# A two-layer decoder on eight cores, with and without TensorE products that nothing reads

## The edit

The table of these products is emptied; all else is as it was. The table listed 19 products, and the trace has them as 38 instructions: single ones at five places, six ahead of step `B0 nd`, six ahead of `F0 xT` and two ahead of `B1 tt.0`.

```diff
 IDLE_PE = """
-C1 k 1 | C0 fk 1 | A1 xT 1 | M0 e.9 1 | B0 nd 6 | F0 xT 6 | B1 tt.0 2 | F0 l.3 1
 """
```

## What the kernel has to compute

```python
x = _layernorm(x + _L0_attn_ref(x, L0_attn_w_qkv, ...), axis=-1)
x = _layernorm(x + _L0_xattn_ref(x, ctx_2048, ctx_2048), axis=-1)
x = _layernorm(x + _L0_ffn_ref(x, L0_ffn_sim_matrix, ...), axis=-1)
x = _layernorm(x + _L1_attn_ref(x, L1_attn_Wq, ...), axis=-1)
x = _layernorm(x + _L1_xattn_ref(x, ctx_2048, ctx_2048, ...), axis=-1)
x = _layernorm(x + _L1_ffn_ref(x, L1_ffn_Wg, ...), axis=-1)
```

## Baseline

| what | value |
|---|---|
| time, median of 3 runs | 179.24 us (178.67 to 200.43) |
| the profiled execution's own time | 179.05 us |
| its span, slowest core (core 6) | 177.3 us |
| spans of the 8 cores | 176.2 to 177.3 us |
| mean granted TensorE clock by core | 0.991 to 0.998 |
| PE busy | 166.0 us (94%) |
| VectorE busy | 116.7 us (66%) |
| ScalarE busy | 77.5 us (44%) |
| products of line 545 (38 instructions) | 275 ns each, median |
| PE's share of the chain that ended last | 69% |

### Profiler output for the unedited kernel

The page is one execution under the profiler, slowest core; times in us unless marked ns, Lnnn a source line. Parts: engine busy times, 40 slices in busy tenths (PEclk is TensorE's granted clock), DMA queues, the critical chain, the costliest instruction groups (busy, mean ns, idle before and its releaser), DMA issues.

```text
span 177.3 us, 3461 instructions; the slowest of 8 cores (176.2 to 177.3 us)
## 1 busy us (share of the span) xinstructions
PE 166.0 (94%) x1254; PEld 120.2 (68%) x1254; DVE 116.7 (66%) x310; ACT 77.5 (44%) x255; POOL 31.8 (18%) x52
## 2 busy tenths in 40 slices
PE   6989999999999999999899989989998999999990
PEld 3767778876666566545495665467896877889760
DVE  0759999883679954499518737876765457457642
ACT  0359698868142014100126760223796463635410
POOL 1505032712100101000100001020100545202811
PEclk9999999999999999999999999999999999999998
DMA  5899999999300069900000000000000000000000
GB/s 161 194 267 323 295 313 365 309 300 307 133 5 4 0 198 343 287 22 0 2 0 4 0 0 2 4 0 0 6 0 0 4 0 0 4 0 0 0 30 30
DMA packets 6512, 17.32 MB, mean 98 GB/s; under 512 B 480, under 2 KB 4832, under 8 KB 5856
## 3 DMA queue, kind: packets, MB, share of 16 engines
q1 hardware_dynamic: 6352, 16.84, 30.8%
q10 hardware_dynamic: 144, 0.26, 0.5%
HBM read 16.84 MB, written 0.26 MB: 96 GB/s over the span
## 4 chain that ended last, share of the span: by engine, by line
PE 69%; ACT 13%; DVE 11%; issue 3%; POOL 1%; DVEq 0%
PE ps L698 20%; PE ps L560 6%; PE ps L892 5%; PE ps L729 4%; PE ps L881 4%; PE ps L567 4%; PE ps L584 4%; ACT moe_sb L992 3%; PE ps L596 3%; PE ps L607 3%; PE ps L908 3%; PE ps L911 2%; ACT attn_room L992 2%; ACT ffn_sb L992 2%; PE ps L550 2%
## 5 line engine op out<-in xcount | busy, mean ns | idle before, releaser
L698 PE MATMUL ps<-moe_sb,attn_room 128*128 128x384 f32 x64 | 22.3, 490 | 0.0
L698 PE MATMUL ps<-moe_sb,m_room 128*128 128x384 f32 x64 | 22.0, 489 | 0.0
L698 PEld LDWEIGHTS ps<-moe_sb,attn_room 128*128 128x128 f32 x64 | 11.5, 190 | 7.8 <-issue 1.7
L698 PEld LDWEIGHTS ps<-moe_sb,m_room 128*128 128x128 f32 x64 | 11.6, 190 | 6.8 <-issue 0.2
L1373 DVE SCALAR_TENSOR_TENSOR m_room<-ps,m_sm,m_room 128x384 f32<-128x384 f32 x15 | 9.1, 610 | 2.3 <-PE ps L698 1.6
L983 ACT ACTIVATE b_room<-ps 128x256 f32<-128x256 f32 x4 | 1.6, 392 | 20.5 <-PE ps L550 20.5
L1373 DVE SCALAR_TENSOR_TENSOR attn_room<-ps,m_sm,attn_room 128x384 f32<-128x384 f32 x15 | 9.2, 612 | 1.0 <-PE ps L698 0.6
L992 ACT ACTIVATE attn_room<-ps,attn_room 128x128 f32<-128x128 f32 x32 | 8.9, 417 | 2.1 <-DVE attn_room L1244 2.1
L1142 POOL TENSOR_TENSOR b_rstd<-b_ve,neg_half 128x1 f32<-128x1 f32 x4 | 2.2, 550 | 41.4 <-DVE b_ve L1234 41.4
L1002 ACT ACTIVATE attn_room<-ps 128x512 f32<-128x512 f32 x16 | 9.1, 676 | 1.3 <-PE ps L596 1.1
L992 ACT ACTIVATE ffn_sb<-ps,ffn_sb 128x128 f32<-128x128 f32 x32 | 8.7, 401 | 1.7 <-DVE ffn_sb L1244 1.7
(11 more groups left out here) (348 smaller groups left out, 384.1 us busy)
## 6 DMA issues: line engine op xcount, KB each, us to landing
moe_sb<-in_moe_qkv SPq DMA_DIRECT2D x4, 1536.0 KB, 18.2
ffn_sb<-in_ffn SPq DMA_DIRECT2D x1, 3656.0 KB, 15.6
wmo<-in_moe_o SPq DMA_DIRECT2D x1, 2048.0 KB, 32.9
cross_sb<-in_cross SPq DMA_DIRECT2D x5, 256.0 KB, 14.4
attn_sb<-in_attn SPq DMA_DIRECT2D x1, 704.0 KB, 34.1
attn_sb<-in_attn SPq DMA_DIRECT2D x2, 256.0 KB, 3.9
attn_sb<-in_attn SPq DMA_DIRECT2D x1, 384.0 KB, 7.4
attn_sb<-in_attn ACTq DMA_DIRECT2D x1, 256.0 KB, 4.2
```

Of the source, the lines that this page charges most:

```text
L698: mm = nc.tensor.matmul(b[:, 0:3 * H0], M.xT[:, c, :], wmoe[:, g, c, j, :], start=(c == 0), stop=(c == KC - 1))
```

## A guess before measuring

The prediction took TensorE to wait for other engines where most products stand, with the slowest core setting the time. Clock falls, plus 2.3 us, less 0.6 for the singles, made plus 1.7: 180.8 us, range 178.0 to 184.0.

## Timing with the edit

The edit cost 2.4% of the run time.

Without the products the kernel takes 1.0245 times as long, 95% interval 1.0197 to 1.0294: 182.13 to 183.82 us in five executions, against 178.67 to 179.24 us in four of before. Executions of about 200 us, in which some cores show a mean granted clock near 0.85 with either kernel, are left out of this and of all that follows, though the median of all, 193.49 us, holds them. The profiled execution took 183.78 us.

What follows compares the result with a forecast made beforehand.

Steps and rivals of the forecast that it cites:

- The fourteen products in groups fill idle time: Ahead of B0's numerators, F0's transpose and B1's first turned probabilities: fourteen products fill TensorE's idle time; removal saves almost nothing directly.
- Two or three of the five single products count: Of five single products possibly in dense work, at about 0.3 us each, two or three count: minus 0.5 to 0.8 us.
- Two gaps of 2.1 us open: TensorE idles 2.1 us after B0's numerators, ending about 1.5 us earlier, before 119.18, and after F0's transpose, before 126.80.
- Gaps of this size let the clock fall on some cores: At the two 2.1 us gaps some of eight cores fall to 1.2 GHz, as about 1.7 us after core 0's work stopped.
- Each fall takes 1 to 2 us from the path: At the two gaps, each clock fall costs 1 to 2 us; a slow core may meet both: plus 2.3 us.
- The other side: At the two gaps, idle time is too short for the clock to fall; only dense singles count: 178.4 us.

## Afterwards

### Why the prediction came out as it did

The main cause is shown: with TensorE's waits left empty at two places, the one around `B0 nd`, the numerators of sequence 0 (six products), and the one around `F0 xT` and `B1 tt.0`, a transpose and the first turned probabilities (eight), its granted clock falls there from 2.4 to 1.2 GHz on some of the cores, and the metric is the slowest core. In the profiled execution the slowest core met two falls of 6.83 us each, and its distance from the first score products to the last product grew from 162.18 us (the median of before) to 167.77; a core of the same execution without a fall took 161.70. With the fourteen products of the two places put back, the five singles left out, no core fell at these places, that distance had a median of 161.72 us, and the kernel took 178.49 us. The time of an execution goes with the worst core: in four of the five executions without the products the slowest core had a mean clock of 0.955 or 0.956, as in the profiled one, and in the fifth, of 182.13 us, the lowest was 0.970.

Point by point:

- **The fourteen products in groups fill idle time, and taking them out buys almost nothing directly: right.** With these fourteen in, and only the singles out, the distance has a median of 161.72 us; with all out, the one core that kept its clock took 161.70.
- **Two or three of the five single products count, for 0.5 to 0.8 us: nearly.** They gave 0.46 us. One, among the experts' products, gave 0.29, and TensorE is never without work there; the three ahead of it gave the other 0.17 together, and the last gave nothing.
- **Two gaps of 2.1 us open: the size was about right, the place was not.** The numerators did not end 1.5 us sooner, as forecast. They had been waiting for ScalarE's features behind the products, and now waited 1.28 us openly; they began only 0.18 us sooner (2.00 instead of 2.18 us behind the start of the products ahead of the filled wait, on every core). Likewise the transpose ahead of the second gap had an input from VectorE to wait for. So each gap is two or three waits, 2.51 and about 1.95 us in all, with short work between. A row that shows a filler's own start says nothing of when the next step's input was ready.
- **Gaps of this size let the clock fall on some cores, and the slowest core counts: right, its reason only in part.** The forecast took an unbroken stop of about 1.7 us for it, as at the end of a core. No single wait was longer than 1.28 us, and the clock still fell: TensorE was busy for 1.96 of the 4 us ahead of the first fall on the slowest core. The Trainium skill, "TensorE: Matmul & The Clock Gate", Part 1, says that the clock is gated by how busy the array has been and knows a full and a half rate. The trace agrees: full stretches read 1.00 or 0.50, and values between are stretches that hold a change.
- **Each fall takes 1 to 2 us from the path, and a core that meets both makes it plus 2.3 us: this is the step that was mis-sized.** A short fall of 3.41 us at half clock took 1.6 us, inside that estimate. But the slowest core met long falls of 6.83 us at both places, and such falls took 2.9 us at the first place and 3.2 at the second, each measured with the other place filled. On the slowest core both together took 6.05 us in place of 2.3. I priced a fall as it would be on a typical core; with eight cores and the maximum, the price is that of the unluckiest. That is why 180.8 us was forecast and 182.1 to 183.8 came. This lies inside the range of 178.0 to 184.0 us, but only near its upper end: the range was wide enough for a price that the sum did not have. The Trainium skill, "TensorE: Matmul & The Clock Gate", Terms, puts the penalty at the throttled time times the lost share of the clock, which as an estimate is 6.83 x 0.5 = 3.4 us here; the runs show a little less.
- **The other side, that the gaps are too short for the clock to fall and 178.4 us comes,** had the right price for a held clock: with the two places filled and the clock held, 178.49 us was measured.

The loss stays below the 6 us of the two falls for two reasons: the singles gave back 0.46 us, and the slowest core of before had started its score products late, at 9.78 us, while the one that fell twice started them at 9.01. 6.05 - 0.46 - 0.77 = 4.8 us, beside 182.0 - 177.3 = 4.7 us by the spans.

### What to carry to other kernels

Work whose result nobody reads may be what holds the clock: before it is taken out, look at the waits it stands in, add up all of TensorE's idle time around them, and look at the granted clock on every core, not the slowest alone. Price a fall by the longest one that any core can meet, and by how much of the path behind it is TensorE's. A filler in dense work is pure cost: of the five singles here, the one among products that never wait cost 0.29 us, and the last one nothing.

### What was not expected of the hardware

- Two cores with timelines equal to 0.01 us up to 117.93 us parted there: one fell to half clock at about 118.0 us and the other never did. With only the first place open four cores of eight fell, with only the second open seven. What decides it for a core is in none of the records read here, and stays open.
- Falls came in two lengths, 3.41 and 6.83 us of half clock. At the first place all that were seen were long; at the second there were both. TensorE was busy through nearly all of both kinds: for 6.28 to 6.81 us of a long one and all of a short one. What goes with the length is when the fall began: all eight long ones in the kept traces began 0.02 to 1.24 us before the first product behind the last wait of their place, all eleven short ones 0.17 to 1.53 us after it. Why was not tested.
- The first fall on the slowest core (core 4), at 118.03 us, came while TensorE had just started work again: the transpose that began at 117.93 us already ran 0.63 instead of 0.44 us. The cost falls on the work behind a wait, not on the wait.
